# Buffer counts in the second layer's attention: four logit tiles and two mask tiles, in place of three and three

## The chip, the cores and the metric

One core of a Trainium2 chip runs the whole program, a graph network of four layers. The metric is the device time of one execution in microseconds (us). Engines are named as in the profile: PE is TensorE, DVE is VectorE, ACT is ScalarE, POOL is GpSimd, and SP is SyncE, which here only issues DMAs. Each engine works through its own list of instructions in order, and waits in it at semaphores.

## The reference, cut to what matters

The program applies four layers in turn to x of 2048 nodes with 128 features, each as x + layer(relu(layernorm(x))), with one 2048 x 2048 adjacency for all. The change touches the layer counted from 0 as number 2, a graph attention with 8 heads of 16 features:

```
h = (x @ W.T).reshape(n, 8, 16)
attn = a_src[:, None, :] + a_dst[None, :, :]
attn = attn + adj[:, :, None] * edge_W[:, 0] + edge_b
attn = where(adj > 0, attn, -inf)
attn = where(attn >= 0, attn, 0.2 * attn)
attn = softmax(attn, axis=1)
h_out = einsum('ijh,jhd->ihd', attn, h)      # then fuse, layernorm, relu
```

So for every head and every pair (i, j) there is a logit, a leaky relu, a mask, an exponential, and a weighted sum over j.

## The kernel before, in words

`layer2_attend` (L1399) computes this after the projections and after a pass that finds, for each head and row i, the value that is subtracted ahead of the exponential. The adjacency stands transposed in SBUF (`k.adjT`), with j on the partitions: 16 blocks of 128 j, and 2048 i along the free dimension. The work is cut into units g. One unit is one head h, one block jb of 128 j, and one half of i (1024 columns). There are 8 x 16 x 2 = 256 units, the half running fastest, then jb, then h. Two units (both halves of one block) make a group G = g // 2, of which there are 128, 16 to a head.

A unit goes through these steps:

- `logits(g)` on DVE (L1555, or L1553 for a unit "on vector") writes the adjacency combined with the row `ND` of the head into a tile of `l2_X`, 128 x 1024 f32, slot g % XR.
- `leaky(g)` reads the tile of X and writes a slot of PSUM, `l2_ps`, slot g % PR. In five units of eight it is an activation on ACT (L1519); in the other three, those with g % 8 = 2, 5 or 7, it is an instruction of DVE (L1562).
- `shift(g)` on PE adds two things onto that PSUM slot by matmuls: `rows` (two matmuls, L1471), and the mask tile of the group (two matmuls, L1474). The mask tile is a slot of `l2_BT`, 128 x 2048 bf16, slot G % BR, and both halves read it. The wait for the mask's DMA stands ahead of all four matmuls of an even unit. At its end it raises `s_add`.
- `exps(g)` on ACT (L1530, or L1528 for units on vector) writes a tile of `l2_E`, slot g % ER.
- `weigh(G)` on PE (L1485, eight instructions in the profile for the group) sums E of both units into `acc`.

The orders are written out by hand. ACT runs exps(g), then leaky(g + 2), for g = 0, 1, ...; PE runs shift(g + 1), then, for odd g, weigh(g // 2); DVE runs logits(g), then leaky(g - 1) where that unit is on vector. Once a head, DVE also copies and divides the sums, and PE turns them back by four transposes. The pattern of the units repeats every eight units, that is every four groups. In the texts below, "mask 0" to "mask 3" is the mask of a group with G % 4 = 0 to 3, and "unit 0" to "unit 7" a unit by g % 8; mask 0 is first needed by the shift of unit 0, mask 1 by that of unit 2, and so on.

What holds each buffer: `logits(g)` waits until leaky(g - XR) has read the slot. SP issues the mask of group G (L1449, 512 KB from DRAM, k.masks) only when `s_add` says that both shifts of group G - BR are done:

```
if G >= BR:
    sp.wait_ge(s_add, 2 * (G - BR + 1))
    sp.wait_ge(s_bt[G % BR], 16 * (G // BR))
sp.dma_start(BT[:, G % BR, :], k.masks[jb]).then_inc(s_bt[G % BR], 16)
```

SP's list also holds, ahead of the mask with jb = 8 of heads 1 to 6, the load of the next head's row ND (L1445, 1 MB, a broadcast to 128 partitions), at the start the rows of the first two heads (L1439), and behind the mask G = 16 two small loads of weights for the step that follows.

Of the kernel before, what the change touches and what calls it, by code (L numbers as in the profile page):

```python
# [1119 lines left out]
def layer2(k):  # L1120
    with ExitStack() as ctx, k.stage_sems():
        w = load_weights(k, ctx, [("L2_eW", [P, H2]), ("L2_eb", [P, H2])])
        V = k.sb(ctx, "l2_V", [P, NB * H2 * VW + 32 - VW])
        ad = k.sb(ctx, "l2_ad", [P, NB, H2])
        srcn = k.sb(ctx, "l2_as", [P, NB, H2])
        rows = k.sb(ctx, "l2_rows", [P, N], BF16)
        nd_rows = k.nc.dram_tensor("l2_nd_rows", (H2, N), F32, kind="Internal").ap()
        per_head = k.sb(ctx, "l2_per_head", [P, 7, H2])
        of_heads = dict(zip(("edge", "inverse", "scale", "descale", "linear", "near", "far"), (per_head[:, n, :] for n in range(7))))
        pick = k.sb(ctx, "l2_pick", [P, H2], BF16)  # L1130
        layer2_project(k, w, V, ad, srcn, nd_rows, of_heads, pick)
        cj = srcn
        bj = k.sb(ctx, "l2_bj", [P, NB, H2])
        layer2_maxima(k, w, ad, srcn, rows, of_heads, cj, bj)
        hout = k.sb(ctx, "l2_hout", [P, NB, D])
        fw = load_weights(k, ctx, [("L2_fuse_WT", [D, D]), ("L2_fuse_b", [P, D])])
        s_fw = k.sem("l2_fuse_weights")
        layer2_attend(k, of_heads, V, ad, rows, nd_rows, hout, pick, cj, bj, fw, s_fw)
        layer2_fuse(k, hout, fw, s_fw)
# [259 lines left out]
def layer2_attend(k, of_heads, V, ad, rows, nd_rows, hout, pick, cj, bj, fw, s_fw):  # L1399


    with ExitStack() as ctx:
        LEAKY_ON_VECTOR = (0, 0, 1, 0, 0, 1, 0, 1)
        PR, XR, ER, BR = 3, 3, 3, 3
        NU = H2 * UNITS
        ND0 = k.sb(ctx, "l2_ND", [P, N])
        ND = (ND0[:, :], k.x[:, :, :].rearrange("p b f -> p (b f)"))
# [1182 lines left out]
```

## Time and profile before

| | us |
|---|---|
| median of 3 runs | 1846.28 (1844.18 to 1847.06) |
| the profiled execution's own time | 1841.11 |
| its span, first to last instruction | 1839.3 |
| the stage `layer2_attend`, as a window of the span | about 764 to 1232 |

The profile comes from one execution. PE is busy for 82% of its span, DVE for 78%, ACT for 66%; in the stage above, the page shows ACT and DVE busy for nine tenths or more in nearly every slice. The clock granted to TensorE is 0.952 of full speed over the span and 1.00 in every window of the stage from 829 us on. Busy shares are averages, and what sets the pace of a stage is read from its waits. Times within the trace are counted from the span's start.

### The profile page before, as it was taken

The page shows a single profiled execution, that of the slowest core. Times are in us where ns is not written, and L with a number is a line of the kernel's source. Part 1 is how long each engine was busy: PE and PEld are TensorE (multiplying, and loading weights), DVE is VectorE, ACT ScalarE, POOL GpSimd, SP SyncE. Part 2 cuts the span into 40 slices and gives each one's busy share as a digit, 9 for nine tenths or more (in the row PEclk, how much of TensorE's full clock was granted, in tenths as well). Part 3 has the DMA queues.
Part 4 walks back from the last instruction along what each step waited for, and adds up shares of the span by engine and source line. Part 5 has one row for each costly group of instructions (what it writes and reads, how often), then busy time and mean ns, then how long its engine had stood idle before and what let it go on. Part 6 is the DMA issues. An engine that isn't in the chain of part 4 may idle for free. (4 is left out here: it accounts for less than half of the span.)

```text
span 1839.3 us, 19896 instructions
## 1 busy us (share of the span) xinstructions
PE 1503.7 (82%) x6700; PEld 609.1 (33%) x6700; DVE 1436.8 (78%) x1659; ACT 1219.5 (66%) x1424; POOL 212.8 (12%) x112
## 2 busy tenths in 40 slices
PE   6998877786687887588888888884996779999996
PEld 4664423332232222322222222232542233433333
DVE  5325469999839999799999999967676878788874
ACT  6665666764459999299999999983117934444432
POOL 0000058777300000000000000002002100000000
PEclk9999989999979999699999999995998989999998
DMA  9104522222222221244544555431446445565541
GB/s 345 48 1 188 203 65 68 66 70 70 80 86 77 92 92 46 95 149 172 172 157 161 172 170 169 148 116 49 184 161 225 163 126 172 160 173 171 169 129 46
DMA packets 84668, 239.24 MB, mean 130 GB/s; under 512 B 10627, under 2 KB 16910, under 8 KB 80718
## 3 DMA queue, kind: packets, MB, share of 16 engines
q1 hardware_dynamic: 84566, 237.96, 38.7%
q8 instruction: 54, 0.88, 0.2%
q14 instruction: 48, 0.39, 0.1%
HBM read 201.03 MB, written 36.90 MB: 129 GB/s over the span
## 5 line engine op out<-in xcount | busy, mean ns | idle before, releaser
L2412 ACT ACTIVATE l_U<-l_ps,l_e 128x1024 f32<-128x1024 f32 x96 | 106.8, 1112 | 141.2 <-PE l_ps L2315 141.2
L2326 PE MATMUL l_acc<-l_W,l_hW 128*128 128x512 f32 x384 | 187.4, 611 | 12.1 <-DVE l_W L2461 5.7
L1519 ACT ACTIVATE l_ps<-l_X,l_ad,l_per_head 128x1024 f32<-128x1024 f32 x160 | 192.4, 1203 | 4.9 <-DVE l_X L1555 4.9
L1308 ACT ACTIVATE l_t<-l_masked,l_ad 128x1024 bf16<-128x1024 f32 x180 | 180.9, 1257 | 0.0
L1530 ACT ACTIVATE l_E<-l_ps 128x1024 f32<-128x1024 f32 x160 | 163.2, 1020 | 14.5 <-PE l_ps L1474 13.3
L979 DVE TENSOR_TENSOR_SCAN l_hs<-l_dA,l_state,l_dBu 128x512 f32<-128x512 f32 x128 | 156.8, 1266 | 16.3 <-POOL l_dBu L719 7.4
L2461 DVE TENSOR_TENSOR l_W<-l_U,adjT 128x1024 f32<-128x1024 f32 x96 | 117.4, 1223 | 52.9 <-ACT l_U L2412 52.5
L719 POOL TENSOR_TENSOR l_dBu<-adjT,l_bc 128x1024 f32<-128x1024 f32 x64 | 150.3, 2354 | 54.6 <-DVE l_hs L979 39.8
L1485 PE MATMUL l_acc<-l_E,l_V 128*32 128x512 f32 x1024 | 136.4, 604 | 23.1 <-DVE l_sums L1569 9.9
L1474 PE MATMUL l_ps<-l_BT,ident_b 128*128 128x512 bf16 x512 | 153.7, 382 | 0.0
L1471 PE MATMUL l_ps<-l_rows,ident_b 128*128 128x512 bf16 x320 | 97.8, 387 | 48.1 <-ACT l_ps L1519 37.0
L788 PE MATMUL l_yp<-l_hs,ident 128*128 128x512 f32 x256 | 129.2, 629 | 3.5 <-DVE l_hs L986 3.5
L2453 DVE SCALAR_TENSOR_TENSOR l_ps<-l_mk,l_de,l_M 128x1024 f32<-128x1024 bf16 x96 | 123.4, 1286 | 5.9 <-DMA l_mk<-l_masks 5.9
L1562 DVE SCALAR_TENSOR_TENSOR l_ps<-adjT,l_per_head,l_X 128x1024 f32<-128x1024 f32 x96 | 123.9, 1291 | 2.6 <-ACT l_E L1530 0.8
L901 ACT ACTIVATE l_dA<-adjT,l_negA 128x512 f32<-128x512 f32 x128 | 85.6, 683 | 54.5 <-DVE l_hs L979 54.1
L1528 ACT ACTIVATE l_E<-l_ps,l_bj,l_per_head 128x1024 f32<-128x1024 f32 x96 | 115.0, 1198 | 1.1 <-PE l_ps L1474 1.1
L1333 DVE TENSOR_TENSOR l_R<-l_R,l_t 128x2048 bf16<-128x2048 bf16 x90 | 105.9, 1218 | 9.1 <-ACT l_t L1308 9.1
L1555 DVE TENSOR_TENSOR l_X<-adjT,l_ND 128x1024 f32<-128x1024 f32 x80 | 97.6, 1221 | 18.5 <-ACT l_ps L1519 13.1
L1555 DVE TENSOR_TENSOR l_X<-adjT,x_nat 128x1024 f32<-128x1024 f32 x80 | 97.7, 1221 | 11.2 <-ACT l_ps L1519 10.9
L2326 PEld LDWEIGHTS l_acc<-l_W,l_hW 128*128 128x128 f32 x384 | 68.6, 191 | 88.9 <-issue 54.6
L324 DVE TENSOR_TENSOR l_P<-l_T,adjT 128x2048 f32<-128x2048 f32 x16 | 36.7, 2292 | 76.4 <-ACT l_T L374 76.4
L1670 POOL TENSOR_TENSOR l_z<-l_z,w_L_ln_g 128x512 f32<-128x512 f32 x4 | 5.2, 1298 | 764.3 <-ACT l_z L1641 764.3
(375 smaller groups left out, 2654.9 us busy)
## 6 DMA issues: line engine op xcount, KB each, us to landing
l_BT<-adj_masks SPq DMA_DIRECT2D x128, 512.0 KB, 3.3
l_mk<-l_masks SPq DMA_DIRECT2D x96, 512.0 KB, 3.6
adjT<-in_adjT SPq DMA_DIRECT2D x16, 1024.0 KB, 5.6
l_bc<-l_b_rows SPq DMA_DIRECT2D x64, 256.0 KB, 3.1
l_masks<-l_mk SPq DMA_DIRECT2D x32, 512.0 KB, 3.7
adj_bf<-l_adj_b SPq DMA_DIRECT2D x32, 256.0 KB, 2.0
adj_masks<-l_mask SPq DMA_DIRECT2D x16, 512.0 KB, 2.9
l_BT<-l_masks SPq DMA_DIRECT2D x16, 512.0 KB, 4.1
```

What stands on the lines that cost most here:

```text
L719: pool.tensor_tensor(dBu[:, g % 2, :, :], du[:, q % 2], row(bc[:, g % BR, :], CB), ALU.mult).then_inc(s_dBu, 1)
L788: mm = pe.matmul(yp[:, cb, :], k.ident[:, :], hs[:, g % HR, cb, :], start=False, stop=False, skip_group_check=True)
L979: v.tensor_tensor_scan(hs[:, g % HR, cb, :], dA[:, (CB * g + cb) % AR, :], dBu[:, g % 2, cb, :], state[:, g % DS, cb:cb + 1], ALU.mult, AL ...
L1308: act.activation(out, masked[:, h % 2, half, :, :].rearrange("p q c -> p (q c)"), ACT.Identity, bias=ad[:, jb, h:h + 1]).then_inc(s_t, 1)
L1474: mm = pe.matmul(ps[:, g % PR, q, :], k.ident_b[:, :], BT[:, G % BR, i], start=False, stop=False, skip_group_check=True)
L1485: mm = pe.matmul(acc[ds(c * 32, 32), :], V[:, ds((jb * H2 + h) * VW, 32)], E[:, (2 * G + c // 2) % ER, ds(c % 2 * CH, CH)], start=jb == 0, ...
L1519: act.activation(ps[:, g % PR, :, :].rearrange("p q c -> p (q c)"), X[:, g % XR, :], ACT.Prelu, bias=ad[:, jb, h:h + 1], scale=of_heads["e ...
L1530: act.activation(E[:, g % ER, :], src, ACT.Exp).then_inc(s_e, 1)
L1555: v.tensor_tensor(X[:, g % XR, :], a, nd, ALU.subtract).then_inc(s_x, 1)
L1562: v.scalar_tensor_tensor(ps[:, g % PR, :, :].rearrange("p q c -> p (q c)"), k.adj_rows(jb, half * HALF, HALF), of_heads["linear"][:, h:h + 1],
L2326: mm = pe.matmul(acc[:, q, :], hW[:, jb, :], W[:, g % 2, ds(q * CH, CH)], start=jb == 0, stop=jb == NB - 1, skip_group_check=True)
L2453: v.scalar_tensor_tensor(ps[:, g % 2, :, :].rearrange("p q c -> p (q c)"), mk[:, g % MR, 0, :], de[:, jb, h:h + 1], M[:, ds(half * HALF, H ...
```

## The change

Two numbers in one line of `layer2_attend` are changed. The ring of `l2_X` gets four tiles, and that of `l2_BT` two.

```diff
-        PR, XR, ER, BR = 3, 3, 3, 3
+        PR, XR, ER, BR = 3, 4, 3, 2
```

What follows from it by the code: `logits(g)` waits for leaky(g - 4) rather than leaky(g - 3). SP waits before it issues the mask of group G for the shifts of group G - 2 rather than G - 3. A tile of X is 4096 bytes to a partition and so is a mask tile, so the two rings take 20480 bytes together as before, `l2_E` begins 4096 bytes higher, and what is allocated behind `l2_BT` stays where it was. There is one semaphore fewer (`l2a_mask2`). Instructions that compute or move data are the same in number, size and order on each engine.

## Rows read from the trace of the kernel before

**Rows 1.** Page, part 1: busy us of each engine.

```profile
PE 1503.7 (82%) x6700; PEld 609.1 (33%) x6700; DVE 1436.8 (78%) x1659; ACT 1219.5 (66%) x1424; POOL 212.8 (12%) x112
```

**Rows 2.** Busy us in one window; then clock, DMA share, GB/s.

```profile
887.00:945.00 58.00, 49.74 (x265) 13.54 (x264) 54.39 (x48) 56.52 (x54) 0.00 (x0) 1.00 0.49 163
```

**Rows 3.** Waits in 764 to 1232: total us, times, longest.

```profile
DVE l_X L1555 <- ACT l_ps L1519: 24.1, 48, 1.4
...
PE l_ps L1471 <- DMA l_BT<-adj_masks: 5.5, 1, 5.5
```

**Rows 4.** Waits of ACT, in 777 to 1226.

```profile
ACT l_E L1530 <- PE l_ps L1474: 11.2, 57, 0.7
```

**Rows 5.** Timeline of DVE: start, us, instruction [idle before it].

```profile
915.90 1.23 DVE L1555 TENSOR_TENSOR l_X<-adjT,l_ND 128x1024 f32<-128x1024 f32 x1 [0.35 <-ACT l_ps L1519]
917.17 1.29 DVE L1562 SCALAR_TENSOR_TENSOR l_ps<-adjT,l_per_head,l_X 128x1024 f32<-128x1024 f32 x1
```

**Rows 6.** Timeline of ACT, an exp of unit 1.

```profile
919.30 1.02 ACT L1530 ACTIVATE l_E<-l_ps 128x1024 f32<-128x1024 f32 x1 [0.19 <-PE l_ps L1474]
```

**Rows 7.** Timeline of PE, one cycle of eight units.

```profile
909.41 0.61 PE L1471 MATMUL l_ps<-l_rows,ident_b 128*128 128x512 bf16 x2 [1.18 <-ACT l_ps L1519]
...
911.82 0.59 PE L1474 MATMUL l_ps<-l_BT,ident_b 128*128 128x512 bf16 x2
912.67 0.61 PE L1471 MATMUL l_ps<-l_rows,ident_b 128*128 128x512 bf16 x2 [0.25 <-ACT l_ps L1519]
...
915.23 0.59 PE L1474 MATMUL l_ps<-l_BT,ident_b 128*128 128x512 bf16 x2
915.92 0.60 PE L1471 MATMUL l_ps<-l_rows,ident_b 128*128 128x512 bf16 x2
...
917.12 1.07 PE L1485 MATMUL l_acc<-l_E,l_V 128*32 128x512 f32 x8 [0.16 <-ACT l_E L1528]
918.22 0.60 PE L1471 MATMUL l_ps<-l_rows,ident_b 128*128 128x512 bf16 x2
...
919.10 0.59 PE L1471 MATMUL l_ps<-l_rows,l_pick 128*128 128x512 bf16 x2
...
920.37 1.07 PE L1485 MATMUL l_acc<-l_E,l_V 128*32 128x512 f32 x8 [0.25 <-ACT l_E L1530]
921.48 0.60 PE L1471 MATMUL l_ps<-l_rows,ident_b 128*128 128x512 bf16 x2
...
923.70 0.61 PE L1471 MATMUL l_ps<-l_rows,ident_b 128*128 128x512 bf16 x2 [1.19 <-ACT l_ps L1519]
```

**Rows 8.** Timeline of SP, an ND load and a mask.

```profile
905.41 0.38 SPq L1445 DMA_DIRECT2D x_nat<-l_nd_rows  x1
...
912.45 0.32 SPq L1449 DMA_DIRECT2D l_BT<-adj_masks  x1
```

**Rows 9.** Landings of L1449: all; issued at 765.0, 794.0, 851.1, 855.3, 908.3, 1212.4.

```profile
DMA to landing us min/median/max: 3.1/3.3/9.1
...
DMA to landing us min/median/max: 7.7/7.7/7.7
...
DMA to landing us min/median/max: 4.5/4.5/4.5
...
DMA to landing us min/median/max: 6.4/6.4/6.4
...
DMA to landing us min/median/max: 4.4/4.4/4.4
...
DMA to landing us min/median/max: 3.9/3.9/3.9
...
DMA to landing us min/median/max: 3.8/3.8/3.8
```

**Rows 10.** Landings of L1445, the six ND loads.

```profile
DMA to landing us min/median/max: 5.4/5.6/8.0
```

**Rows 11.** Timeline, PE's first weight load behind the first mask.

```profile
772.81 0.14 PEld L1471 LDWEIGHTS l_ps<-l_rows,ident_b 128*128 128x128 bf16 x2 [6.34 <-ACT l_ps L1519]
```

## The prediction

> **What bounds the kernel now.** I read the page first, then the busy time by window, then the waits, then the timelines of one cycle. The page says only that no engine is full over the whole span [rows 1]. Inside the changed stage it is different: in a window of 58 us ACT is busy for 56.5 us and DVE for 54.4 us, with the clock at 1.00, the higher level of 2.4 GHz [rows 2]. So ACT is the engine that the stage runs at, DVE is 2 us behind it, and PE at 49.7 us has room on average. The waits say which way the dependence goes. DVE waits for ACT: 24.1 us in 48 waits before it may overwrite a tile of X [rows 3]. In 777 to 1226 ACT waits for nothing but PE, 57 times and 11.2 us in all [rows 4], typically 0.19 us ahead of the exp of unit 1 [rows 6] (unit 4 has the same pattern). It never waits for DVE there. The mask DMA has held up PE exactly once, by 5.5 us, at the start of the stage, where the first mask queues behind two megabytes of ND rows [rows 3]. A cycle of eight units takes 14.29 us, the distance of two shifts of unit 4, 909.41 and 923.70 [rows 7], and the stage holds 32 of them.
>
> The reader should see that the change gives a buffer to DVE, which is not the bound, and takes one from a transfer that today lands well in time. All depends on how much of "well in time" is left.
>
> **The fourth tile of X.** It removes DVE's wait for leaky(g - 3). What then? At 915.90 DVE has waited 0.35 us for a leaky of ACT, writes X in 1.23 us, and starts its own leaky (L1562) at 917.17 [rows 5]. That one needs a PSUM slot, which comes free when the exp of unit 7 has ended; the weighed sum that waits for the same exp starts at 917.12 [rows 7]. So with X written 0.35 us earlier, DVE's leaky still starts at about 917.15, because the ring of PSUM slots, PR = 3, is unchanged: the same wait only changes its name, from "l_X <- ACT l_ps" to "l_ps <- ACT l_E". What ACT needs from DVE, tiles of X, already lies ready. Gain: at least 0, at most the whole 11.2 us that ACT waits in the steady part [rows 4]. I take 0, as those waits are for PE, whose shift of unit 1 starts when ACT's own leaky of that unit has ended.
>
> **Two mask tiles.** The mask of group G now goes out when the shifts of G - 2 are done, so it takes the issue time that the mask of G + 1 has today. The path is: last matmul of the releasing shift ends, SP issues 0.04 us later (911.82 + 0.59 = 912.41 [rows 7], issue at 912.45 [rows 8]), the load lands 3.3 us after its issue in the median [rows 9], and PE starts some 0.1 us after the landing (765.03 + 7.7 = 772.7 [rows 9], weight load at 772.81 [rows 11]). That is 3.44 us from the end of the releasing shift. Against it stands what each mask of a cycle has, from the same timeline [rows 7]:
>
> Mask 0: released by the shift of unit 5, ended at 912.41. Issue 912.45, landed 915.75, usable 915.85. PE's shift of unit 0 starts at 915.92. It is 0.07 us early. If later, PE still absorbs a little: it idles 0.16 us before the weighing at 917.12, and that ends at 918.19, 0.03 us ahead of the next shift at 918.22. So 0.07 + 0.19 = 0.26 us, that is a landing up to 3.56 us, costs nothing. Beyond it every 0.1 us pushes the shift of unit 1, which ACT already waits for [rows 6], and is paid in full.
>
> Mask 1: released by unit 7's shift, ended at 915.23 + 0.59 = 915.82; usable at 919.26. PE wants it at 919.10. It is 0.16 us late in an ordinary cycle. But PE idles 0.25 us before the weighing at 920.37, so this lateness is hidden, and the next exp that could feel it has about another 1 us.
>
> Mask 2: released by unit 1's shift, ended at about 919.25 (ACT's exp follows at 919.30 [rows 6]); usable at 922.69, wanted at 923.70: 1.0 us to spare. Mask 3: the shift of unit 3 starts at 921.48 and ends 1.03 us later, as that of unit 1 did (918.22 to 919.25); usable at 925.95, wanted at 912.67 + 14.29 = 926.96: 1.0 us. Behind each late start on PE stand the other matmuls in its list, and behind those only ACT's exps.
>
> So ordinary cycles cost 0. The Trainium skill, in "Trainium Kernel Development and Optimization", section Best Practices, asks for double-buffering so that loads overlap with compute; by it two mask tiles would be as good as three, a cost of 0 for all masks. The rows above agree in the sum only, since one mask of four is late and another stands 0.07 us from it.
>
> **Loads that land late.** The issue times of the trace stay, each serving the group before. Of those that will serve a mask 0, two are over 3.56 us: 855.3 with 4.4 and 1212.4 with 3.8 [rows 9]. They cost 0.84 + 0.24 = 1.1 us. Masks 2 and 3 can stand 4.3 us; 794.0 with 4.5 and two more with 4.4 exceed that, together 0.4 us. Mask 1 has one of 4.4, at its limit, 0. Today's latest ones hardly count, for their issue times pass from a mask 0 to a mask 3.
>
> **The ND loads.** Each stands in SP's list right ahead of a mask 0 (jb = 8) and moves with it. Today one is issued at 905.41 [rows 8] and with 5.6 us [rows 10] lands at 911.0; the mask issued at 908.3 lands at 912.2, 3.9 us later [rows 9], 1.2 us behind the ND load. After the change ND goes out at 908.3 + 0.4 and lands at 914.3, and a mask 1.2 us behind it would land at 915.5, before its ordinary 915.75. I cost this at 0; if the 0.6 us stayed, it would be 3.9 - 3.56 = 0.34 us in each of six heads, 2.0 us. The ND rows themselves are wanted half a head later, far off. At the start the first two masks and the ND rows keep their order, and mask 2 has its 1.0 us, so 0. The two small loads behind G = 16 move by one group as well, and are wanted only after the stage.
>
> **Sum.** 0 (X) + 1.1 + 0.4 + 0 (ND) = 1.5 us. The profiled execution takes 1841.1 us for itself and would take 1842.6. The median of the runs shown stands 5.2 us above that execution, so 1847.8 us.
>
> **Rivals.** (A) The first mask of each four is late in every cycle. It is decided at 3.56 us from issue to landing, and my estimate of the ordinary case, 3.3, is only 0.26 below, of which 0.19 is idle time of PE read from single rows. For it speaks that more loads are near: of today's 31 loads for a mask 0, ten take 3.9 us or more (three of the values are 3.9, 4.5 and 6.4 [rows 9]); seven of about 4.0 cost 0.42 each, with 0.9, 0.9 and 2.8 that is 7.6 us, if the late landings go with the mask rather than with the time: 1853.9 us. If instead all loads or the hand-over were 0.4 us slower, it is 32 x 0.14 = 4.5 us, 1850.8; at 3.9 us for all, 32 x 0.34 = 10.9 us, 1857.2. Against it: the set of transfers and their spacing stay, DMA moves only 163 GB/s in the stage [rows 2], and the late ones lie at times when other transfers run.
>
> (B) The freed DVE shortens ACT's waits. All of [rows 4] gone would be 1835.1 us; half, 1840.7. For it speaks only that DVE at 54.4 of 58 us is nearly full. Against it, ACT never waits for DVE, and DVE's leaky is held by PSUM.
>
> (C) The change does what it says but is not seen at all, 1846.3; it falls in my forecast's bounds.
>
> **How the numbers follow.** Forecast with (C): 0.68. (A): 0.24. (B): 0.08. A measurement of this kernel tells about 0.2%, 3.7 us, from no change, so "same" is 1842.6 to 1850.0. The forecast lies in it, and so do the mildest of (A) and of (B), but the forecast can also come out above: I give faster 0.07, same 0.69, slower 0.24. The forecast's own range is 1844 to 1850. The range for 8 in 10 goes up to (A)'s 1853.9 and leaves out its worst case, and reaches down only a little towards (B): 1843.5 to 1853.9.
>
> **What would show it.** Right: DVE's wait for ACT on X is nearly gone and one of much the same size on E stands in its place; ACT's waits stay near 11 us; PE shows about 30 short waits for the mask DMA at unit 2, of 0.1 to 0.2 us, and few at unit 0; the distance of two shifts of unit 4 stays 14.29 us in most cycles. Wrong: PE waits for masks in most groups with G % 4 = 0, cycles of 14.4 us and more, ACT waiting longer ahead of unit 1; or on the other side ACT's waits well under 10 us.

## The result, and the profile after

| | kernel before | changed kernel |
|---|---|---|
| median, us (13 runs each) | 1844.82 (1842.03 to 1847.06) | 1852.85 (1848.43 to 1856.83) |
| ratio of the two, 95% interval | | 1.0041 [1.0031, 1.0052] |
| the profiled execution, its own time | 1841.11 | 1848.92 |
| its span | 1839.3 | 1847.1 |

The change makes the kernel slower by 0.4%, some 8 us. Measured twice more, the same pair gave 1.0047 and 1.0023 (below), so the loss is 4 to 9 us. It lies inside the stage: ACT's exps of units on vector run from 778.5 to 1230.1 in the kernel before and from 777.6 to 1236.7 in the changed one, 451.6 and 459.1 us, so 7.5 of the 7.8 us of span. First the row of the kernel before (minimum, median and maximum in ns, then first and last start):

```profile
L1528 ACT ACTIVATE l_E<-l_ps,l_bj,l_per_head x96: 1191/1194/1210, 778.5 to 1230.1; 128x1024 f32<-128x1024 f32 x96
```

and the same row of the changed kernel:

```profile
L1528 ACT ACTIVATE l_E<-l_ps,l_bj,l_per_head x96: 1190/1195/1207, 777.6 to 1236.7; 128x1024 f32<-128x1024 f32 x96
```

The instructions last as long as before. What grew is waiting. These are waits of the changed kernel in the stage (us in total, times, longest), of ACT, of DVE and, from 776 us on, of PE:

```profile
ACT l_E L1530 <- PE l_ps L1474: 20.0, 62, 2.1
...
DVE l_ps L1562 <- ACT l_E L1528: 35.5, 49, 1.6
...
PE l_ps L1471 <- DMA l_BT<-adj_masks: 16.7, 18, 1.8
```

DVE's wait for the X tile [rows 3] is gone and a longer one for the PSUM slot stands in its place, 35.5 us for 24.1; the prediction had named the exchange. PE waits for masks 18 times after the start of the stage, where it never did before. And ACT's wait for PE is up. Of the 20.0 us, 2.7 us are the first two exps, 2.06 and 0.68, as before; the other 17.3 us stand against 10.5 us in the kernel before, the 11.2 us of [rows 4] less its longest, 0.7.

An ordinary mask is on time. The one of group 64, a mask 0, is issued at 999.8 and lands 3.1 us later, while its shift starts at 1003.26. The ordinary mask 1 makes its shift late by 0.2 to 0.3 us, which nobody on ACT feels. Most of the loss is made of ten single cases. Here is one, group 68, also a mask 0: SP issues it at 1014.09, and this is how long that one takes to land (minimum, median and maximum of one load).

```profile
DMA to landing us min/median/max: 4.7/4.7/4.7
```

The timeline of the changed kernel around its landing (start, us, instruction, idle time before it) shows the mask going through PE to ACT:

```profile
1018.60 1.21 ACT L1519 ACTIVATE l_ps<-l_X,l_ad,l_per_head 128x1024 f32<-128x1024 f32 x1
...
1018.96 0.59 PE L1471 MATMUL l_ps<-l_rows,ident_b 128*128 128x512 bf16 x2 [1.50 <-DMA l_BT<-adj_masks]
...
1019.91 1.06 PE L1485 MATMUL l_acc<-l_E,l_V 128*32 128x512 f32 x8
...
1020.02 1.03 ACT L1530 ACTIVATE l_E<-l_ps 128x1024 f32<-128x1024 f32 x1 [0.22 <-PE l_ps L1474]
...
1020.91 0.60 PE L1471 MATMUL l_ps<-l_rows,ident_b 128*128 128x512 bf16 x2
...
1021.98 1.02 ACT L1530 ACTIVATE l_E<-l_ps 128x1024 f32<-128x1024 f32 x1 [0.94 <-PE l_ps L1474]
```

PE waits 1.50 us for the DMA and starts the shift of unit 0 at 1018.96. Behind it stand the weighing and then the shift of unit 1, which waits for nothing but PE's own list and starts at 1020.91. ACT's exp of unit 1 waits 0.94 us in place of the 0.19 us of [rows 6]. That is the chain of the prediction, shift, weigh, shift, exp.

Why did this load take 4.7 us? The DMA view of the changed kernel from 1014 to 1018.8 shows one packet of another queue among those of the mask, and the view of 999.8 to 1002.9, around the mask of group 64, has none. First the former (packets, MB, share of the 16 engines), then the latter:

```profile
q1 hardware_dynamic: 164, 0.61, 43.2%
q8 instruction: 1, 0.02, 1.2%
...
q1 hardware_dynamic: 144, 0.52, 47.3%
```

The packet is a block of 16 KB of instructions. Its 1.2% of 16 engines over 4.8 us is 0.9 us of one engine. If a mask is complete only when the last of its engines is, one engine held up for so long would explain the landing; that is argued, and no run takes the blocks away. What the trace shows is how the two go together. Between 777 and 1237 there are 17 such blocks in the profile of the changed kernel:

```profile
q8 instruction: 17, 0.28, 0.3%
```

Of the masks from group 4 on that do not stand behind an ND load, 20 have such a block in transit while they are under way, and 11 of these take 3.9 us or more; of the 98 others one does. All five long waits of ACT that are not at an ND load (groups 22, 60, 68, 83 and 99; 0.74 to 1.11 us each) have one in transit. The other five are at groups 40, 56, 72, 88 and 104, each the mask 0 with jb = 8, right behind an ND load. For group 72 the mask is issued at 1029.4 and lands 4.3 us later. The timeline has the ND load's issue ahead of it and ACT's exp behind it:

```profile
1025.67 0.37 SPq L1445 DMA_DIRECT2D x_nat<-l_nd_rows  x1
...
1036.92 1.03 ACT L1530 ACTIVATE l_E<-l_ps 128x1024 f32<-128x1024 f32 x1 [0.84 <-PE l_ps L1474]
```

The ten cases are waits of 0.41 to 1.11 us, 7.8 us together. Less the 0.19 us that the eight of them at units 1 and 4 have anyway (8 x 0.19 = 1.5 us), they make 6.3 of the 7.5 us: 4.0 at instruction blocks, 2.3 at ND loads. Most of the rest is in smaller waits of ACT, of 0.08 to 0.25 us, at groups 19, 37, 39, 45 and 51 and at unit 0 of group 68, 1.1 us together.

Groups 83 and 99 are a case of their own. Each has jb = 3 and needs a mask 3, and by the count of the prediction a mask 3 may take 4.3 us to land. The first cycle of a head is different. There PE waits for DVE to copy the sums before it may weigh, and the shift of unit 3, which releases the mask of group 83, stands behind that. These are the weighing, the shift of unit 3 and the shift of unit 6 in the kernel before:

```profile
1064.37 1.07 PE L1485 MATMUL l_acc<-l_E,l_V 128*32 128x512 f32 x8 [1.41 <-DVE l_sums L1569]
1065.37 0.60 PE L1471 MATMUL l_ps<-l_rows,ident_b 128*128 128x512 bf16 x2
...
1069.79 0.60 PE L1471 MATMUL l_ps<-l_rows,ident_b 128*128 128x512 bf16 x2 [0.23 <-ACT l_ps L1519]
```

The shift of unit 3 takes 1.03 us and ends at 1066.40. To 1069.79 that is 3.39 us, where the cycle of [rows 7] has 4.45. Less 0.14 us for issue and hand-over, a landing of 3.25 us is free there, and an ordinary one takes 3.3. In the changed kernel the mask of group 83 took 4.3 us, and PE's shift of unit 6 and ACT's exp of it read:

```profile
1074.27 0.59 PE L1471 MATMUL l_ps<-l_rows,ident_b 128*128 128x512 bf16 x2 [1.35 <-DMA l_BT<-adj_masks]
...
1075.33 1.03 ACT L1530 ACTIVATE l_E<-l_ps 128x1024 f32<-128x1024 f32 x1 [1.11 <-PE l_ps L1474]
```

The seven masks at this place (groups 19, 35, 51, 67, 83, 99 and 115) cost 2.2 us together, almost all of it at 83 and 99. So half of the 4.0 us at instruction blocks is late loads that met a margin one microsecond smaller than that of the cycle in [rows 7].

### The profile page after: what moved, and what is told of

Same layout as the page of the kernel before. It is cut to its first block and busy times, and to the rows that moved or that the text cites. A ratio compares the mean times of both kernels' runs of the same rounds, so it can differ in the third digit from the quotient of the medians.

```text
span 1847.1 us, 19897 instructions
## 1 busy us (share of the span) xinstructions
PE 1503.0 (81%) x6700; PEld 607.5 (33%) x6700; DVE 1432.9 (78%) x1659; ACT 1220.5 (66%) x1424; POOL 213.0 (12%) x112
## 5 line engine op out<-in xcount | busy, mean ns | idle before, releaser
L1530 ACT ACTIVATE l_E<-l_ps 128x1024 f32<-128x1024 f32 x160 | 163.3, 1021 | 21.4 <-PE l_ps L1474 20.0
L1562 DVE SCALAR_TENSOR_TENSOR l_ps<-adjT,l_per_head,l_X 128x1024 f32<-128x1024 f32 x96 | 124.0, 1292 | 37.5 <-ACT l_E L1528 35.5
L1528 ACT ACTIVATE l_E<-l_ps,l_bj,l_per_head 128x1024 f32<-128x1024 f32 x96 | 115.0, 1198 | 1.6 <-PE l_ps L1474 1.5
```

The costliest lines, as they stand in the source:

```text
L1530: act.activation(E[:, g % ER, :], src, ACT.Exp).then_inc(s_e, 1)
L1562: v.scalar_tensor_tensor(ps[:, g % PR, :, :].rearrange("p q c -> p (q c)"), k.adj_rows(jb, half * HALF, HALF), of_heads["linear"][:, h:h + 1],
```

## The experiments

Theory 1: the whole loss is PE waiting for masks that are issued one group later; the fourth tile of X does nothing. Rivals: the place of the tiles in memory, the fourth tile of X, or a busier queue. Ratios are to the kernel before, measured beside each.

**Masks alone.** Against the kernel before:

```diff
-        PR, XR, ER, BR = 3, 3, 3, 3
+        PR, XR, ER, BR = 3, 3, 3, 2
```

> Three tiles of X as before, two mask tiles. Theory 1 (all of the loss comes from mask loads that land after PE wants them): about +7 us against the kernel before, as the changed kernel has, ACT's waits for PE again near 20 us in the stage. Theory 2 (the fourth tile of X, or that l_E lies 4096 bytes higher, has a part): less than +4 us. If the fourth X tile helped a little and the masks cost more: over +9 us.

Measured: 1848.76 against 1843.55 us, 1.0030 [1.0019, 1.0041], 5.5 us by the ratio. Most or all of the loss comes with the masks. DVE's wait is back under its old name, and ACT's wait for PE at L1530 is 19.7 us, as in the changed kernel (20.0).

**The ND load moved by two groups.** On top of the changed kernel:

```diff
-                    if jb == 8 and 1 <= h < H2 - 1:
+                    if jb == 10 and 1 <= h < H2 - 1:
```

> The changed kernel, with the ND load of each head two groups later in SP's list (ahead of jb = 10, a mask 2, instead of jb = 8, a mask 0). Theory 1 (five of the ten long waits are a mask 0 queued behind an ND load, about 0.3 to 0.7 us each): 2 to 3.5 us less than the changed kernel, so +4 to +5.5 us against before; no wait of ACT over 0.3 us at groups 40, 56, 72, 88 and 104. Rival (the loads are late there for another reason, and moving the ND load only moves the waits): still +7 us.

Measured: 1845.76 us, 1.0017 [1.0004, 1.0029]. By the ratios that is 3.1 us over before, less than I expected, and 2.4 us less than masks alone. The two intervals overlap, so by the times this share is not firm; the traces are what shows it. The five waits at groups 40, 56, 72, 88 and 104 are gone in its profile; the exp of unit 1 of group 72 has its ordinary wait:

```profile
1035.59 1.03 ACT L1530 ACTIVATE l_E<-l_ps 128x1024 f32<-128x1024 f32 x1 [0.19 <-PE l_ps L1474]
```

So the ND load is what makes these late, and its share agrees with what the trace of the changed kernel gave, 2.3 us. What is left of the waits over 0.3 us are seven, at six groups (15, 22, 53, 60, 68 and 83), all with an instruction block in transit.

**Three tiles, released as late as with two.** On top of the kernel before:

```diff
-                        sp.wait_ge(s_add, 2 * (G - BR + 1))
+                        sp.wait_ge(s_add, 2 * (G - 1))
```

> The kernel before with all its buffers (three and three), but SP waits for the shifts of G - 2, as with two tiles. Theory 1 (only the time of issue matters): +7 us, the same as masks alone. Rival (the two-tile ring costs by where it lies in memory, or by PE reading a slot next to one being written): clearly under +3 us.

Measured: 1848.98 us, 1.0029 [1.0017, 1.0041], the same as masks alone to 0.2 us in the median. All the buffers of the kernel before are there, in their old places, and the loss is complete. The moment of issue is the cause, not the memory.

**Three tiles, released one unit sooner than that.**

```diff
-                        sp.wait_ge(s_add, 2 * (G - BR + 1))
+                        sp.wait_ge(s_add, 2 * (G - 1) - 1)
```

> The kernel before with three and three, SP waits for the first shift of group G - 2 only, one unit earlier than with two tiles. One shift earlier is 1 to 2 us more for each load. Theory 1 (a load that takes up to 4.7 us is on time for a mask 0): 0 to +1 us. Rival (the loss grows with every delay of the issue, as through a busier queue): +3 us or more.

Measured: 1844.86 us, 1.0000 [0.9988, 1.0012]. One shift earlier, and nothing is lost. ACT's exps run as in the kernel before:

```profile
L1528 ACT ACTIVATE l_E<-l_ps,l_bj,l_per_head x96: 1190/1194/1211, 778.3 to 1229.9; 128x1024 f32<-128x1024 f32 x96
```

The loss is a threshold and not a slope. In this profile loads are as late as in the changed kernel (the masks of groups 45, 53 and 121 take 5.1 to 5.4 us, at instruction blocks), and none takes longer than the time this release gives it.

**The changed kernel again**, for the question whether the fourth tile of X costs something.

> The changed kernel itself, on one chip with the next three. Theory 1: +5 to +8 us. If the fourth tile of X costs something by itself, it is clearly above the +5.4 us that masks alone cost (over +8 us).

Measured: 1851.86 against 1843.19 us, 1.0047 [1.0031, 1.0064]. With 1.0041 before, the two lay 2 to 3 us above masks alone, which was measured on another chip than this. I took this for a third theory and tested it further down.

**Short mask loads.** On top of the changed kernel; three quarters of each mask are left out:

```diff
-                    sp.dma_start(BT[:, G % BR, :], k.masks[jb]).then_inc(s_bt[G % BR], 16)
+                    n = N if G < BR else CH
+                    sp.dma_start(BT[:, G % BR, 0:n], k.masks[jb][:, 0:n]).then_inc(s_bt[G % BR], 16)
...
-                        act.activation(E[:, g % ER, :], src, ACT.Exp, bias=bj[:, jb, h:h + 1], scale=of_heads["scale"][:, h:h + 1]).then_inc(s_e, 1)
+                        act.activation(E[:, g % ER, :], src, ACT.Exp, bias=k.eps[:, :], scale=0.0).then_inc(s_e, 1)
...
-                        act.activation(E[:, g % ER, :], src, ACT.Exp).then_inc(s_e, 1)
+                        act.activation(E[:, g % ER, :], src, ACT.Exp, scale=0.0).then_inc(s_e, 1)
```

> The changed kernel, but each mask load after the first two moves only 512 of 2048 columns (128 KB), and the two exp instructions get a scale of 0 so that stale masks overflow nothing. It leaves out three quarters of each mask, so its output is not the reference's. Theory 1 (loads landing late are all there is): the load lands about 0.9 us sooner (3/4 of the 1.25 us by which 512 KB loads follow each other), so all of the loss goes except the latest ones: -1 to +2 us against before. Rival (something else in the two-tile ring or the X tile costs): still +5 us or more.

Measured: 1834.28 us, 0.9951 [0.9935, 0.9967], 9.0 us below before, which neither theory had. The rows of ACT say why. The exp with one scale per partition, L1528, became one with a constant scale, and its median fell from 1194 to 1104 ns:

```profile
L1529 ACT ACTIVATE l_E<-l_ps,eps x96: 1100/1104/1115, 778.3 to 1221.9; 128x1024 f32<-128x1024 f32 x96
```

And the waits of ACT from 775 to 1226:

```profile
ACT l_E L1531 <- PE l_ps L1475: 13.2, 58, 2.1
```

These are what the experiment was for. Of the 13.2 us 10.5 lie behind the start (from 780 us on), as in the kernel before, and PE waits for no mask there. 96 times 0.09 us is 8.6 us of an engine that sets the pace, so my own edit gave nearly all of the gain. Net of the exps the loss is gone (-9.0 + 8.6 = -0.4 us). The loads landed 2.2 us after their issue, in the median.

**Four half mask tiles.** On top of the changed kernel, in its memory and with its four tiles of X:

```diff
-        PR, XR, ER, BR = 3, 4, 3, 2
+        PR, XR, ER, BR = 3, 4, 3, 4
-        BT = k.sb(ctx, "l2_BT", [P, BR, N], BF16)
+        BT = k.sb(ctx, "l2_BT", [P, BR, HALF], BF16)
-                    if G >= BR:
-                        sp.wait_ge(s_add, 2 * (G - BR + 1))
-                        sp.wait_ge(s_bt[G % BR], 16 * (G // BR))
-                    sp.dma_start(BT[:, G % BR, :], k.masks[jb]).then_inc(s_bt[G % BR], 16)
+                    for g in (2 * G, 2 * G + 1):
+                        if g >= BR:
+                            sp.wait_ge(s_add, g - BR + 1)
+                            sp.wait_ge(s_bt[g % BR], 16 * (g // BR))
+                        sp.dma_start(BT[:, g % BR, :], k.masks[jb][:, ds(g % 2 * HALF, HALF)]).then_inc(s_bt[g % BR], 16)
```

(PE waits for, and reads, the half tile of each unit.)

> Four tiles of X; the two mask tiles cut into four half tiles of 1024 columns, each loaded by itself (256 KB) when the shift of unit g - 4 is done, in the same memory. The release comes one unit (1 to 2 us) sooner and the load is about 0.6 us shorter. Theory 1: back to 0, within 1.5 us of before, no wait of PE for a mask after the start. Rival (twice as many DMAs, and SP's issue time, cost as much as they save): +4 us or more.

Measured: 1841.83 against 1843.19 us, 1.0000 [0.9987, 1.0013]. The loss is gone in the same memory. (Six tiles of 4096 bytes are 24576 bytes to a partition; the 20480 in the description of the change is a slip, on which nothing rests.) PE has one wait for a mask after 780, of 0.5 us, which does not reach ACT. The fourth tile of X is in this kernel and gains nothing that the times show.

**Another order on ACT.** On top of the kernel before, since the trace shows that ACT's only steady wait is the 0.19 us ahead of an exp that directly follows an exp:

```diff
                     exps(g)
-                    if g + 2 < NU:
+                    if g % 8 in (0, 3):
+                        leaky(g + 3)
+                    elif g % 8 not in (1, 4) and g + 2 < NU:
                         leaky(g + 2)
```

> The kernel before, three and three, with another order on ACT: where two exps follow each other (after g % 8 = 0 and 3) the leaky of g + 3 goes between them. It takes away the 0.19 us that ACT waits for the shift of units 1 and 4, 11.2 us in all, and adds a wait of that leaky for the exp right ahead of it, which I estimate at 0.1 to 0.15 us each time, 6 to 10 us. Expected: -1 to -5 us. Rival: the order delays another unit (the exps of units 2 and 5 come closer to their shifts) and it is +2 us or more.

Measured: 1840.45 us, 0.9985 [0.9973, 0.9997], 2.8 us below before. ACT's waits for PE from 780 to 1223 fall from 10.4 us, 55 times, to:

```profile
ACT l_E L1530 <- PE l_ps L1474: 2.0, 7, 0.3
```

and its exps take 449.0 us from the first to the last of L1528 (774.9 to 1223.9) in place of 451.6. Of the 8.4 us of waits that went, a third arrived. In a cycle of eight units two waits of 0.19 us went and three of about 0.1 us came, too short for the view of waits: 0.09 us ahead of each of the two moved leakys, for the exp right ahead of it, as estimated, and 0.11 us ahead of the exp of unit 7, which I had not foreseen.

**Does the fourth tile of X cost?** Masks alone, the changed kernel, and the changed kernel with DVE held to its old lead, on one chip:

> Three tiles of X, two of the mask, beside the changed kernel on one chip. Measured so far apart: 0.30% for this, 0.41 and 0.47% for the changed kernel. Theory 1 (masks are all): the same as the changed kernel, both +5 to +8 us, within 1.5 us of each other. Theory 3 (the fourth tile of X costs about 3 us when masks are tight): +5.5 us here and +8.5 us there.

> The changed kernel again, as the partner of masks alone. Theory 1: within 1.5 us of it. Theory 3: about 3 us above it.

```diff
-                    if g >= XR:
-                        wait_leaky(v, g - XR)
+                    if g >= 3:
+                        wait_leaky(v, g - 3)
```

> The changed kernel with four tiles of X, but logits(g) still waits for leaky(g - 3), so DVE runs no further ahead than before. Theory 3a (DVE running further ahead is what costs): as masks alone. Theory 3b (the place of the tiles in memory costs): as the changed kernel. Theory 1: all three the same.

Measured against the same runs of the kernel before (1845.36 us): 1851.55, 1847.88 and 1849.03 us, 1.0028 [1.0017, 1.0039], 1.0023 [1.0012, 1.0034] and 1.0025 [1.0015, 1.0034]. The medians lie further apart than the ratios, since each kernel's runs spread over 7 to 9 us; by the intervals the three are the same. The third theory falls: the 3 us between the measurements were not the X tile. The same kernel's ratio was 1.0047 on one chip and 1.0023 on another, and the two intervals just meet, so this may be noise, the chip or something else; nothing here tells which. So a comparison of such kernels across measurements is good to about 3 us only.

Eight profiled executions have the release of two tiles: three of the changed kernel, and five of experiments that keep that release. They show how much of the loss repeats. The instruction blocks come at the same places of the lists, one for about 16 units, to within some three units. ACT waits over 0.3 us at group 60 in all eight and at group 83 in seven, each time with a block in transit; at others, such as 7, 15, 22, 53 and 99, in four or five of the eight. Behind the ND loads, which seven of the eight have at jb = 8, it does so at groups 40, 56 and 88 in all seven, at 72 and 104 in six and at 24 in five.

**Half tiles and ACT's order together.**

> Four tiles of X, four half mask tiles and ACT's new order together. If the two edits are independent: as the new order alone, -2 to -4 us. If the fourth tile of X pays once ACT no longer waits for PE (it removed the last waits at the start of each head, 7 x 0.3 us): -4 to -6 us. Rival: the new order makes the masks late again, 0 or above.

Measured: 1841.63 against 1845.36 us, 0.9989 [0.9977, 1.0002]. No better than the order alone, whose ratio was 0.9985. The waits of 0.28 us at the start of each head are still there, so X tiles were not behind them, and the hope for -4 us or more is refuted. Of the kernels here that compute the reference's output, the order on ACT with the tiles of before is the one whose whole interval lies below 1.

A fourth tile of X next to three whole mask tiles was not run. The half tiles stand in for it.

## Why the prediction was right, and where not

The measured 1852.85 us lies in the stated range, near its upper end, and outside the forecast's own, 1844 to 1850. The sign was not the one I gave most chance: I had 0.69 on no change and 0.24 on slower. The forecast was 1.5 us more than before; measured were 7.6 us by the ratio and 8.0 by the medians. What happened is nearest to rival (A), in the form in which it was priced at 1853.9 us: some masks late by a lot, and not all of them by a little. That its 7.6 us is what was measured is partly luck. It put all ten late loads at masks 0; in the trace seven of the ten long waits are there, and the other three, at masks 2 and 3, are 2.7 of the 6.3 us.

- **What bounds the stage, and the fourth tile of X: right.** The wait changed its name and not its effect. The direct comparison of masks alone with the changed kernel (1.0028 and 1.0023), and the half tiles at 1.0000, show no gain clear of noise.
- **The hand-over and the four margins: right in the ordinary cycle, wrong at the start of a head.** From issue to landing 3.3 us, from landing to PE 0.1 us, mask 0 just in time, mask 1 late and hidden, masks 2 and 3 with 1 us to spare: the mask 2 of group 22 landed after 4.94 us, and 4.94 - 4.3 = 0.64 us is what it cost ACT (0.84 - 0.19 = 0.65). But I read the margins from one cycle. In the first cycle of heads 1 to 7 the mask 3 has 3.25 us and not 4.3, and I had put it at nothing: 2.2 us. The experiments with three tiles hold it from both sides: with this release the loss is complete, one unit sooner it is zero.
- **The point of decision for mask 0, 3.56 us: right to about 0.2 us.** Group 72: 4.3 - 3.56 = 0.74 us by the rule, and 0.84 - 0.19 = 0.65 at unit 1 in the trace. Group 68: 4.7 - 3.56 = 1.1, and 0.75 at unit 1 with 0.22 at unit 0.
- **Ordinary cycles cost 0: right.** Groups such as 64 show no loss, and 16 of 29 distances between shifts of unit 4 are still 14.3 us. The sign I gave for it was not: the view has no 30 short waits at unit 2 but 18 waits in all, nine at masks 0, four each at masks 1 and 3, one at a mask 2. ACT's waits did not stay near 11 us either.
- **"The issue times of the trace stay", 1.5 us: wrong.** I took the late loads from the list of one execution and only renamed them. None of the five that make up the 1.5 us cost anything: the masks that took over those times, of groups 24, 124, 7, 15 and 106, landed after 3.31, 3.57, 3.25, 3.47 and 4.03 us, below their margins or, for group 124, 0.01 us above, and ACT felt none. By the same rule the 6.4 us of the load issued at 851.1 would have been 2.1 us more, which I left out without a figure; it did not come back either. Other loads were late in their place, at instruction blocks. Those come at the same places of the lists in both kernels, but they now meet the loads at another point: of the masks with a block in transit, 11 of 20 took 3.9 us or more, and in the profile of the kernel before 6 of 24. The right estimate was a rate: 17 blocks in the stage, each in the way of a load for about a microsecond if it meets one. Measured: 4.0 us in the profiled execution.
- **The ND loads at 0: wrong.** I argued that a mask lands 1.2 us behind the ND load, and that this was early enough. Group 72 landed 4.3 us after its issue and 2.2 us behind the ND load, although that had been issued 3.75 us ahead of it and not 2.9. The bound that I had given for this, 2.0 us, is what it cost: 2.3 us in the trace and 2.4 us between masks alone and the kernel with the load moved. Why the distance did not help is not settled; one of these loads, that of group 72, also has a small instruction block under way.
- **The chances.** A forecast of no change rested on 0.26 us of slack per mask at 32 places. Ten of the 31 loads in the old trace for that place exceeded it, and I set this aside with an argument on a single trace. The count itself should have moved the most likely case to slower.

The Trainium skill, in "Trainium Kernel Development and Optimization", section Key Constraints, says that DMAs issued from the queues of SP, ACT and POOL all run on the same 16 DMA engines and interleave. In this stage SP alone issues, so no run here shows that; what the trace shows beside it is that the instruction queue, which the page does not list there, goes with late loads too (11 of 20 against 1 of 98). In "Runtime: NRT & Kernel Launch", section Instruction fetch mechanics, it says that instructions are refilled in blocks of 16 KiB over a DMA queue of the engine's own, at a cost that is mostly hidden. The 16 KB packets of the trace agree with the former. What a refill costs the engine that fetches, no run here shows; a data load in flight at the same time often landed about a microsecond late (in the median 4.0 us for the 20 with a block, 3.3 for the 98 without).

## What to carry to other kernels

When a ring of buffers loses a tile, work out for each place in the cycle the time from the release to the need, also in the cycles that are not ordinary, such as the first of a head. Put against it the slowest loads of the trace and not the median, each as a rate of collisions and not at the times at which one execution had them. The memory of a ring can be worth more in smaller tiles if it is released by the consumer in smaller steps: here four halves did what two wholes could not. And a buffer for an engine that the pacing engine never waits for was worth nothing here, however much that engine waited.

## What the runs showed of the hardware that was not expected

A 128 x 1024 exp from PSUM takes 1.194 us with a bias and a scale per partition, 1.104 us with a bias per partition and a constant scale, and 1.023 us with neither. The Trainium skill, in "ScalarE: Activation LUTs", section What ACT_TABLE_LOAD costs, states some 93 ns for each such operand; the run shows 90 and 81. On an engine that sets the pace, 96 such operands were 8.6 us, more than the whole change under study.

Loads into 128 partitions landed 3.3 us after their issue with 512 KB, 2.8 us with 256 KB and 2.2 us with 128 KB, so four times the bytes took 1.1 us more, and most of the time of a mask load did not depend on its size.
